# An AdaLN block on eight cores: the modulation rows in halves and quarters, the gate applied last, and four weight units in the first pass

## Chip, cores and metric

One Trainium2 chip, eight cores, one program on all of them, each core with its own 512 of the 4096 tokens (256 of each of two batches). The metric is the device time of the slowest core in microseconds (us), the median of several runs.

## The reference

```python
mod = (_silu(L0_c) @ L0_wmod).reshape(L0_c.shape[0], 6, 1, -1)
sa, ca, ga, sb, cb, gb = (mod[:, 0], mod[:, 1], mod[:, 2], mod[:, 3], mod[:, 4], mod[:, 5])
ga = (2 * (ga >= 0) - 1) * jnp.maximum(jnp.abs(ga), 0.25)   # gb alike
h = _layernorm(x, axis=-1) * (1 + ca) + sa
x = x + ga * _L0_attn_ref(h)
h = _layernorm(x, axis=-1) * (1 + cb) + sb
x = x + gb * _L0_ffn_ref(h, W_gate, W_up, W_down)
```

x is 2 x 2048 x 1024, c is 2 x 1024, wmod 1024 x 6144, the weights of the feed-forward 2752 x 1024. The attention works per feature: for each of the 1024 features the two batches attend to each other (`scores = einsum('lnc,lmc->lnm')` over the 2048 tokens, a 2 x 2 softmax, `msg = einsum('lnm,lmc->lnc')`, and h is added). So what it needs of all tokens are, per feature, sums of the normalised x, of its squares and of the product of the two batches. The feed-forward is `(silu(h Wg) * (h Wu)) Wd`.

## The kernel before

Each core reads all of x and sums it up by itself; nothing passes between cores.

**Pass over x.** Sixteen pairs of tiles (128 tokens of batch 0 and of batch 1, 1024 features each) go through a ring of eight buffers `xt`. For pair i VectorE takes the statistics of both streams (L473, L476), ScalarE the root (L346), VectorE the reciprocal (L486) and `shift` = -mean x rstd, one number per token (L489), and normalises stream 0 in place (L494); ScalarE normalises stream 1 in place (L353) and squares both (L361), except stream 0 of pairs 2, 5, 8, 11, 14, which GpSimd squares (L302), and of pair 15, which VectorE does (L510). GpSimd multiplies the two streams (L307). TensorE sums these over the tokens with a column of ones, `unit`, into two PSUM banks (L741, L749). VectorE's order is statistics(i), then scales(i-1). Pairs 4 and 5 are the core's own tokens: TensorE turns them raw and normalised to features-first (L724), and ScalarE copies them to `x_f` and `xhat_f` (L339), 16 copies in all.

**Modulation.** silu(c) times wmod comes as twelve parts of 512 columns (2 MB each). `modulate(j)` is eight fp32 matmuls (16 passes in the trace), L762; a group of parts collects in one bank, ScalarE or VectorE copies it to SBUF (`mod_rows`, L390, L574), `turn_rows` turns it (L773), and VectorE takes it (L524). Groups have 4, 2, 4 and 2 parts: sa and ca; ga; sb and cb; gb. The first four parts run within or right behind the pass over x, after the sums of pairs 5, 9, 13 and 15. The last group is computed on VectorE during the feed-forward.

**Bridge.** VectorE turns sums and modulation into scores, ScalarE does the exponential (L394), and three coefficients per feature and batch come out, already multiplied by the gate (L587). ScalarE writes `scaled` (L401), VectorE mixes in the other batch (L596), and GpSimd (six tiles) and VectorE (two, L602) add `scaled`. TensorE sums the features for the mean meanwhile (L787), and spreads it to all partitions (L781); VectorE centres (L609), ScalarE squares (L408), then come the variance, its root and inverse (L622), a second spread, and per feature tile k the normalisation (L624), the affine step (L426 on ScalarE, L638 on VectorE), and the split of x into `x_hi` and `x_lo` (L430, L619, L325), since each product of the feed-forward is made of three fp32r matmuls: hi x hi, lo x hi, hi x lo.

**Feed-forward.** 43 weight units (gate and up in turn, 128 rows each) form 22 tiles. ScalarE rounds a unit (L414), VectorE takes the rest (L614; unit 1 on GpSimd, L318); they lie in a ring of five buffers. Tile 0 runs while x_hi comes in (L864, L875, L876); tiles 1 to 21 follow (L891 to L893); tiles alternate between PSUM banks 0, 1 and 2, 3. Tile t needs tile t-2 read out (`h_done`). The down projection (L917 to L920) takes 16 units.

All orders are written out by hand per engine; SyncE issues all loads in its own order, and a load of a ring waits for its buffer.

## Time and profile before

| | us |
|---|---|
| median of 3 runs | 497.21 (496.52 to 554.5) |
| span of the profiled execution, slowest core | 495.2 |
| spans of the eight cores | 491.3 to 495.2 |
| TensorE busy | 448.2 |
| VectorE busy | 248.0 |
| ScalarE busy | 179.7 |
| GpSimd busy | 66.7 |

The profiled execution is given by its span alone, from its first to its last instruction; the median is of other executions and includes what lies around the span. Busy times are of the slowest core and of the whole span. A matmul's duration in the trace overlaps its neighbours': the distance of two starts is what one costs.

### The profile page before, as it was taken

To read this page: it belongs to the slowest core of one execution; us is meant where nothing else is said; L and a number is where in the kernel's file an instruction comes from. 1 tells how busy PE (TensorE), PEld (TensorE's weight loads), DVE (VectorE), ACT (ScalarE), POOL (GpSimd) and SP (SyncE) were. 2 spreads that over 40 slices of the span, in tenths; PEclk is the share of its full clock that TensorE was granted. 3 is DMA by queue.
4 is the path that set the end of the run, shared out by engine and by line. 5 is a ranking of instruction groups with operands and counts; after the bars stand their busy time and mean duration, and the time that the engine had idled before them with its cause. 6 is when DMAs were issued, how large, how long until landed. Compare 5 with 4: busy or idle time off the path is not lost.

```text
span 495.2 us, 5897 instructions; the slowest of 8 cores (491.3 to 495.2 us)
## 1 busy us (share of the span) xinstructions
PE 448.2 (91%) x2424; PEld 330.0 (67%) x2424; DVE 248.0 (50%) x395; ACT 179.7 (36%) x228; POOL 66.7 (13%) x45
## 2 busy tenths in 40 slices
PE   0389588978689999999999999999999999999997
PEld 0134122443468888888888878888888777788775
DVE  2899999497973456614356643343425332322100
ACT  2598777364572322214333222232424121221100
POOL 1357677142320000000000000000000000000000
PEclk9999987997899999999999999999999999999999
DMA  7999999999522222273322224323006334234000
GB/s 219 342 334 338 338 334 345 332 336 337 196 82 90 85 87 85 85 255 120 135 85 86 85 85 145 143 92 130 35 1 234 102 115 135 73 129 138 21 23 21
DMA packets 14140, 78.59 MB, mean 159 GB/s; under 512 B 1824, under 2 KB 1952, under 8 KB 10528
## 3 DMA queue, kind: packets, MB, share of 16 engines
q1 hardware_dynamic: 14112, 78.21, 46.7%
q8 instruction: 19, 0.31, 0.2%
q14 instruction: 9, 0.07, 0.0%
HBM read 76.10 MB, written 2.10 MB: 158 GB/s over the span
## 4 chain that ended last, share of the span: by engine, by line
PE 75%; DVE 8%; ACT 1%; issue 1%; DVEq 0%; ACTq 0%
PE ps L891 15%; PE ps L893 15%; PE ps L892 15%; PE ps L920 8%; PE ps L917 8%; PE ps L919 8%; DVE x_f L596 2%; PE ps L741 1%; PE ps L762 1%; DVE x_raw L638 1%; DVE xd L624 1%; PE ps L773 1%; DVE xd L609 1%; DVE w_lo L614 1%; DVE bn L473 1%
## 5 line engine op out<-in xcount | busy, mean ns | idle before, releaser
L891 PE MATMUL ps<-x_hi,w_hi 128*128 128x512 f32 x328 | 127.9, 390 | 0.8 <-DVE w_lo L614 0.8
L893 PE MATMUL ps<-x_hi,w_lo 128*128 128x512 f32 x328 | 127.6, 389 | 0.0
L892 PE MATMUL ps<-x_lo,w_hi 128*128 128x512 f32 x328 | 127.6, 389 | 0.0
L614 DVE TENSOR_TENSOR w_lo<-w_raw,w_hi 128x1024 fp32r<-128x1024 f32 x42 | 51.4, 1230 | 68.6 <-ACT w_hi L414 68.0
L891 PEld LDWEIGHTS ps<-x_hi,w_hi 128*128 128x128 f32 x328 | 61.6, 188 | 14.7 <-DVE w_lo L614 1.2
L892 PEld LDWEIGHTS ps<-x_lo,w_hi 128*128 128x128 f32 x328 | 61.6, 188 | 12.8
L893 PEld LDWEIGHTS ps<-x_hi,w_lo 128*128 128x128 f32 x328 | 61.6, 188 | 12.7
L920 PE MATMUL ps<-h_hi,d_lo 128*128 128x512 f32 (+1 forms) x176 | 69.3, 394 | 0.0
L917 PE MATMUL ps<-h_hi,d_hi 128*128 128x512 f32 x176 | 69.2, 393 | 0.0
L414 ACT CAST w_hi<-w_raw 128x1024 fp32r<-128x1024 f32 x43 | 45.1, 1054 | 64.0 <-DMA w_raw<-wgu 63.6
L741 PE MATMUL ps<-xt,unit 128*32 128x512 f32 x128 | 37.7, 723 | 32.4 <-ACT sq L361 32.0
L919 PE MATMUL ps<-h_lo,d_hi 128*128 128x512 f32 x168 | 65.4, 389 | 0.0
L649 DVE TENSOR_TENSOR d_lo<-d_raw,d_hi 128x1408 fp32r<-128x1408 f32 x16 | 26.0, 1626 | 61.8 <-ACT d_hi L436 61.7
L441 ACT ACTIVATE h_raw<-ps 128x512 f32<-128x512 f32 (+1 forms) x22 | 13.2, 600 | 92.9 <-PE ps L893 92.9
L436 ACT CAST d_hi<-d_raw 128x1408 fp32r<-128x1408 f32 x16 | 22.0, 1377 | 67.7 <-DMA d_raw<-wdn 67.7
L473 DVE BATCH_NORM_STATS2 bn<-xt 128x6 f32<-128x512 f32 x64 | 39.6, 682 | 11.8 <-DMA xt<-x 10.5
L741 PEld LDWEIGHTS ps<-xt,unit 128*32 128x32 f32 x128 | 8.1, 123 | 54.2 <-issue 54.2
L676 DVE TENSOR_TENSOR h_raw<-ps,h_raw 128x512 f32<-128x512 f32 (+1 forms) x22 | 15.2, 692 | 57.4 <-ACT h_raw L441 57.4
L307 POOL TENSOR_TENSOR cross<-xt 128x1024 f32<-128x1024 f32 x16 | 38.9, 2433 | 33.2 <-ACT xt L353 24.8
L920 PEld LDWEIGHTS ps<-h_hi,d_lo 128*128 128x128 f32 (+1 forms) x176 | 33.0, 187 | 9.4 <-issue 2.8
L917 PEld LDWEIGHTS ps<-h_hi,d_hi 128*128 128x128 f32 x176 | 33.0, 188 | 8.3 <-issue 1.7
L741 PE MATMUL ps<-sq,unit 128*32 128x512 f32 x128 | 37.7, 725 | 0.0
(124 smaller groups left out, 414.5 us busy)
## 6 DMA issues: line engine op xcount, KB each, us to landing
wm<-wmod SPq DMA_DIRECT2D x12, 2048.0 KB, 18.7
w_raw<-wgu SPq DMA_DIRECT2D x42, 512.0 KB, 4.2
xt<-x SPq DMA_DIRECT2D x16, 1024.0 KB, 15.1
d_raw<-wdn SPq DMA_DIRECT2D x16, 704.0 KB, 4.8
out<-x_f SPq DMA_DIRECT2D x8, 256.0 KB, 4.3
w_raw<-wgn SPq DMA_DIRECT2D x1, 512.0 KB, 4.4
eye_t<-eye SPq DMA_DIRECT2D x1, 64.0 KB, 8.1
ct<-cT SPq DMA_DIRECT2D x1, 8.0 KB, 8.4
```

The costliest lines, as they stand in the source:

```text
L307: g.tensor_tensor(cross[i % CROSS_RING][:], xt[i % XRING][:, 0, :], xt[i % XRING][:, 1, :], ALU.mult).then_inc(cross_done, 1)
L414: s.copy(w_hi[m % W_RING][:], w_raw[m % W_RING][:]).then_inc(whi_done, 1)
L473: v.bn_stats(bn[i % 2][:, n, h, :], xt[i % XRING][:, n, h * HALF:(h + 1) * HALF]).then_inc(bn_done, 1)
L614: v.tensor_tensor(w_lo[m % W_RING][:], w_raw[m % W_RING][:], w_hi[m % W_RING][:].bitcast(F32), ALU.subtract).then_inc(w_done, 1)
L649: v.tensor_tensor(d_lo[u % D_RING][:], d_raw[u % D_RING][:], d_hi[u % D_RING][:].bitcast(F32), ALU.subtract).then_inc(d_done, 1)
L741: ins = mm(ps[q * QP:(q + 1) * QP, SUMS[h], :], to_row0, of[:, h * HALF:(h + 1) * HALF], start=i == 0, stop=i == NPAIR - 1 and (q + h) % 2 ...
L891: mm(bank, hi[:, w], x_hi[:, k, :], start=k == 0, stop=False)
L892: mm(bank, hi[:, w], x_lo[:, k, :], start=False, stop=False)
L893: ins = mm(bank, lo[:, w], x_hi[:, k, :], start=False, stop=k == KD - 1)
L917: mm(bank, hi[:, w], h_hi[:, t, :], start=t == 0, stop=False)
L919: mm(bank, hi[:, w], h_lo[:, t, :], start=False, stop=False)
L920: ins = mm(bank, lo[0:n, w], h_hi[0:n, t, :], start=False, stop=t == NTILE - 1)
```

## The change

In the pass over x, streams are no longer normalised by VectorE except in the two own pairs. The sum matmuls read raw stream 0 and take the scale from their weights: `pick` holds per pair 68 columns, with rstd at columns 33 and 65, the negative mean times rstd at 1 and 66, and 1 at column 0. A third sum row thus gathers rstd x (raw product), and a small matmul with `ones` gathers the offset. ScalarE squares raw stream 0 with scale and bias. GpSimd squares stream 1 of seven pairs (1, 3, ..., 13), after the product. No modulation part runs inside the pass.

The columns of wmod are regrouped: first half of sa and ca, second half of both, ga in halves, sb and cb in quarters, gb. Attention is done half by half and leaves out the gate; `att` gets scaled plus mixed; the gate comes later, in `residual`. TensorE takes the gate into the mean's weights (`gate_pad`). Three of the four quarters of sb and cb are computed and turned inside the first pass of the feed-forward, which now holds units 0 to 3 (tiles 0 and 1) in banks 0 to 3. Their low parts are all made by GpSimd. Units are rounded two tiles ahead, with a sixth buffer used once. The place of the own pairs (4 and 5) is the same in both kernels.

```diff
-POOL_SQUARES = (2, 5, 8, 11, 14)
+POOL_SQUARES = (1, 3, 5, 7, 9, 11, 13)
-PART_COUNTS = (4, 2, 4, 2)
+PART_COUNTS = (2, 2, 1, 1, 1, 1, 1, 1, 2)
-AFTER_PAIR = (7, 12)
-AFTER_SUM = (5, 9, 13, 15)
+SLOT_OF_PART = (0, 1, 2, 3, 0, 1, 2, 4, 2, 4, 2, 2)
+EARLY = 4
+SPARE = 5
...
-                v.scalar_tensor_tensor(shift[i % 2][:], mv[i % 2][:, 1, 0:1], -1.0, rstd[i % 2][:, 1:2], ALU.mult, ALU.mult).then_inc(
-                    shift_done, 1)
-                if FIRST_OWN <= i < FIRST_OWN + OWN:
+                for n in range(NB):
+                    if is_own(i) and n == 0:
+                        continue
+                    ins = v.tensor_scalar(pick[:, i, 1 + 65 * n:2 + 65 * n], mv[i % 2][:, n, 0:1], pick[:, i, 33 + 32 * n:34 + 32 * n], -1.0,
+                                          ALU.mult, ALU.mult)
+                ins.then_inc(shift_done, 1)
+                if is_own(i):
...
+                if i in POOL_SQUARES:
+
+                    if i >= 2:
+                        pool.wait_ge(pair_summed, i - 1)
+                    g.tensor_tensor(sq[NB * (i % 2) + 1][:], xt[i % XRING][:, 1, :], xt[i % XRING][:, 1, :], ALU.mult).then_inc(sq_pool, 1)
...
+            def residual(h):
+                for k in range(h * KH, (h + 1) * KH):
+                    for n in range(NB):
+                        ins = v.scalar_tensor_tensor(x_f[:, k, batch(n)], att[:, k, batch(n)], gate[:, 0, n, k:k + 1],
+                                                     x_f[:, k, batch(n)], ALU.mult, ALU.add)
+                    ins.then_inc(x2_done, 1)
...
+            attention(0)
+            attention(1)
+            dve.wait_ge(att_done, KD)
+            dve.wait_ge(x_summed, 1)
+            for h in range(NHALF):
+                take_halves(G_GA + h, 2, h)
+                gate_of(0, half_of(h))
+                dve.wait_ge(gate_done, h + 1)
+                residual(h)
...
                 if k < KD:
                     pe.wait_ge(xhi_done, k + 1)
-                    for m in units_of(0):
+                    for m in range(EARLY):
                         mm(ps[:, m, :], w_hi[m][:, k * P:(k + 1) * P], x_hi[:, k, :], start=k == 0, stop=False)
+                q = k // KQ + 1
+                if q < NQ:
+                    if k % KQ == 0:
+                        modulate(FIRST_PART[G_B + q])
+                    else:
+                        turn_rows(G_B + q)
                 if k == 1:
 
-                    pe.wait_ge(w_lo1_done, 1)
-                    pe.wait_ge(w_done, 1)
+                    pe.wait_ge(w_lo_pool, EARLY)
```

GpSimd's order in the pass over x, pairs 1 to 5, before (`cross` is the product of the two streams, `sq` a square, `xt` the pair's buffer):

```order
14 L307 TENSOR_TENSOR cross_85<-xt_73 128x1024
15 L302 TENSOR_TENSOR sq_80<-xt_74 128x1024
16 L307 TENSOR_TENSOR cross_86<-xt_74 128x1024
17 L307 TENSOR_TENSOR cross_87<-xt_75 128x1024
18 L307 TENSOR_TENSOR cross_84<-xt_76 128x1024
19 L302 TENSOR_TENSOR sq_82<-xt_77 128x1024
20 L307 TENSOR_TENSOR cross_85<-xt_77 128x1024
```

And with the change:

```order
17 L345 TENSOR_TENSOR cross_89<-xt_77 128x1024
18 L350 TENSOR_TENSOR sq_87<-xt_77 128x1024
19 L345 TENSOR_TENSOR cross_90<-xt_78 128x1024
20 L345 TENSOR_TENSOR cross_91<-xt_79 128x1024
21 L350 TENSOR_TENSOR sq_87<-xt_79 128x1024
22 L345 TENSOR_TENSOR cross_88<-xt_80 128x1024
23 L345 TENSOR_TENSOR cross_89<-xt_81 128x1024
24 L350 TENSOR_TENSOR sq_87<-xt_81 128x1024
```

A square stood ahead of every third pair's product; now one stands behind the product of every second pair.

TensorE's order from the last products' sums to the first matmul of the feed-forward, before (`wm` is a modulation part, `mod_rows` its rows to be turned, the last two rows begin the first pass):

```order
120 L762 MATMUL ps<-wm_56,silu_pad 32x512 x8
121 L814 MATMUL ps<-sel_t,stat_rows 128x5 x8
122 L773 MATMUL ps<-sel_t,mod_rows_90 128x8 x4
...
131 L781 MATMUL ps<-sum_f,rows_of 128x128 x4
132 L762 MATMUL ps<-wm_56,silu_pad 32x512 x8
133 L762 MATMUL ps<-wm_53,silu_pad 32x512 x8
134 L787 MATMUL ps<-xsq,unit 32x128 x32
135 L762 MATMUL ps<-wm_54,silu_pad 32x512 x8
136 L781 MATMUL ps<-rstd_f,rows_of 128x128 x4
137 L773 MATMUL ps<-sel_t,mod_rows_92 128x8 x4
138 L864 MATMUL ps<-x_hi,w_hi_67 128x512
```

And with the change:

```order
121 L823 MATMUL ps<-wm_53,silu_pad 32x512 x8
...
123 L875 MATMUL ps<-sel_t,stat_rows 128x5 x8
124 L823 MATMUL ps<-wm_54,silu_pad 32x512 x8
125 L836 MATMUL ps<-sel_t,mod_rows_96 128x4 x4
...
137 L823 MATMUL ps<-wm_55,silu_pad 32x512 x8
138 L850 MATMUL ps<-xsq,unit 32x128 x32
139 L836 MATMUL ps<-sel_t,mod_rows_100 128x2 x4
140 L844 MATMUL ps<-rstd_f,rows_of 128x128 x4
...
144 L922 MATMUL ps<-x_hi,w_hi_73 128x512
145 L823 MATMUL ps<-wm_57,silu_pad 32x512 x8
...
150 L836 MATMUL ps<-sel_t,mod_rows_101 128x2 x4
```

A modulation part now stands between the statistics and the first turn, none between variance and second spread, and the parts of the last three quarters, with their turns, stand inside the first pass.

VectorE's order from the softmax to the centring, before (`prob` the softmax, `coef_pad` the coefficients, L596 the mixing):

```order
108 L569 TENSOR_TENSOR prob<-prob,tmp_146 128x2x8 x2
109 L574 COPY mod_rows_91<-ps 128x512
...
118 L583 TENSOR_TENSOR coef_pad<-tmp_147,tmp_148 128x16
119 L524 COPY mod<-ps 128x16
...
124 L587 TENSOR_TENSOR coef_pad<-coef_pad,gate 128x16 x3
125 L596 SCALAR_TENSOR_TENSOR x_f<-xhat_f,coef_pad,x_f 128x256 x10
126 L602 TENSOR_TENSOR x_f<-x_f,scaled 128x512
127 L596 SCALAR_TENSOR_TENSOR x_f<-xhat_f,coef_pad,x_f 128x256 x6
128 L602 TENSOR_TENSOR x_f<-x_f,scaled 128x512
129 L609 SCALAR_TENSOR_TENSOR xd<-ps,x_f 128x1024 x3
```

And with the change:

```order
104 L637 TENSOR_TENSOR coef<-tmp_154,tmp_155 128x2x4
105 L641 SCALAR_TENSOR_TENSOR att<-xhat_f,coef,att 128x256 x8
106 L573 COPY mod<-ps 128x2x4 x2
...
138 L637 TENSOR_TENSOR coef<-tmp_154,tmp_155 128x2x4
139 L641 SCALAR_TENSOR_TENSOR att<-xhat_f,coef,att 128x256 x8
140 L573 COPY mod<-ps 128x2x4
...
145 L648 SCALAR_TENSOR_TENSOR x_f<-att,gate_pad,x_f 128x256 x8
...
151 L648 SCALAR_TENSOR_TENSOR x_f<-att,gate_pad,x_f 128x256 x8
152 L667 SCALAR_TENSOR_TENSOR xd<-ps,x_f 128x1024 x3
```

The chain that ends in `coef` stands twice (rows 72 to 104 and 106 to 138), the mixing is split in two, and sixteen operations of the residual are new on this engine; the additions of `scaled` are gone from it and from GpSimd.

## Rows read from the trace of the kernel before

**Rows 1.** Busy time of each engine by stage (windows)

```profile
core 7: us, PE busy (x) PEld busy (x) DVE busy (x) ACT busy (x) POOL busy (x), PEclk, DMA share, GB/s
7.80:89.60 81.80, 57.23 (x436) 20.14 (x440) 72.98 (x145) 58.47 (x76) 48.24 (x21) 0.92 1.00 335
89.60:115.80 26.20, 22.67 (x328) 13.01 (x320) 20.94 (x66) 12.46 (x23) 8.96 (x6) 0.93 0.99 334
...
145.30:371.00 225.70, 225.66 (x1002) 186.08 (x1003) 98.96 (x120) 67.30 (x85) 0.00 (x0) 1.00 0.29 105
```

**Rows 2.** Chain of waits: start, us, engine, what

```profile
79.00 3.64 PE ps L741 x16
...
83.63 1.72 PE ps L762 x16
...
89.63 1.72 PE ps L762 x16
91.35 1.88 PE ps L814 x16
93.23 0.91 PE ps L773 x8
94.23 0.27 DVE mod L524 x2
...
98.42 0.70 DVE mod_rows L574
...
115.78 3.50 DVE xd L609 x3
...
124.81 1.09 PE ps L781 x8
...
145.34 0.50 PE ps L891
...
310.06 0.79 PE ps L773 x8
```

**Rows 3.** Timeline of VectorE: start, us, line, operation

```profile
17.86 2.47 DVE L473 BATCH_NORM_STATS2 bn<-xt 128x6 f32<-128x512 f32 x4
...
20.50 0.11 DVE L486 RECIPROCAL rstd<-std 128x2 f32<-128x2 f32 x1
...
34.10 0.15 DVE L486 RECIPROCAL rstd<-std 128x2 f32<-128x2 f32 x1
34.28 1.25 DVE L489 SCALAR_TENSOR_TENSOR shift<-mv,rstd 128x1 f32<-128x1 f32 x1
35.45 0.80 DVE L494 TENSOR_SCALAR xt<-xt,mv,rstd 128x1024 f32<-128x1024 f32 x1
...
76.39 2.47 DVE L473 BATCH_NORM_STATS2 bn<-xt 128x6 f32<-128x512 f32 x4
...
101.76 0.88 DVE L596 SCALAR_TENSOR_TENSOR x_f<-xhat_f,coef_pad,x_f 128x256 f32<-128x256 f32 x2
...
122.81 0.95 DVE L622 RECIPROCAL rstd_f<-std_f 128x128 f32<-128x128 f32 x1 [2.36 <-ACT std_f L417]
...
127.02 1.84 DVE L631 TENSOR_SCALAR cb<-mod 128x16 f32<-128x16 f32 x1
```

**Rows 4.** Timeline of GpSimd

```profile
33.16 2.35 POOL L307 TENSOR_TENSOR cross<-xt 128x1024 f32<-128x1024 f32 x1 [2.33 <-ACT xt L353]
...
51.72 2.35 POOL L307 TENSOR_TENSOR cross<-xt 128x1024 f32<-128x1024 f32 x1 [3.53 <-PE ps L741]
...
80.17 1.90 POOL L302 TENSOR_TENSOR sq<-xt 128x1024 f32<-128x1024 f32 x1 [0.82 <-DVE xt L494]
...
126.50 2.34 POOL L318 TENSOR_TENSOR w_lo<-w_raw,w_hi 128x1024 fp32r<-128x1024 f32 x1 [11.87 <-ACT w_hi L414]
```

**Rows 5.** Timeline of ScalarE in the bridge

```profile
101.76 8.02 ACT L401 ACTIVATE scaled<-xhat_f,coef_pad 128x256 f32<-128x256 f32 x16 [2.65 <-DVE coef_pad L587]
```

**Rows 6.** Timeline of TensorE: the first matmuls of x_hi

```profile
130.30 0.98 PE L864 MATMUL ps<-x_hi,w_hi 128*128 128x512 f32 x2 [3.61 <-ACT x_hi L430]
```

More of the change, by code:

```diff
@@ L133, in build @@
     std = [small(f"std{r}", [NB]) for r in range(2)]
-    rstd = [small(f"rstd{r}", [NB]) for r in range(2)]
-    shift = [small(f"shift{r}", [1]) for r in range(2)]
     rows_of = small("rows_of", [NQUARTER, P])
@@ L187, in batch, with half_of, group_of, w_slot @@
         return slice(n * CC, (n + 1) * CC)
-    def slot_of(part):
-        return GB_SLOT if part >= FIRST_G else part % len(wm_at)
+    def half_of(h):
+        return slice(h * KH, (h + 1) * KH)
     def loads_of(part):
-        return sum(slot_of(i) == slot_of(part) for i in range(part + 1))
+        return sum(SLOT_OF_PART[i] == SLOT_OF_PART[part] for i in range(part + 1))
+    def group_of(part):
+        return max(g for g in range(len(FIRST_PART)) if FIRST_PART[g] <= part)
     def units_of(t):
         return (2 * t, 2 * t + 1) if t < NTILE - 1 else (2 * t,)
+    def w_slot(m):
+        return m if m <= SPARE else (m - SPARE - 1) % W_RING
+    def w_loads(m):
+        return sum(w_slot(i) == w_slot(m) for i in range(m + 1))
+    def w_tile_before(m):
+        return max((i // 2 + 1 for i in range(m) if w_slot(i) == w_slot(m)), default=0)
+    def is_own(i):
+        return FIRST_OWN <= i < FIRST_OWN + OWN
+    def casts_at(t):
+        return [m for m in (2 * t + SPARE, 2 * t + SPARE + 1) if SPARE < m < NUNIT]
     PIECES = KD // 2
@@ L212, in load_part @@
             def load_part(j):
-                before = [i for i in range(j) if slot_of(i) == slot_of(j)]
+                before = [i for i in range(j) if SLOT_OF_PART[i] == SLOT_OF_PART[j]]
                 if before:
@@ L430, in _ @@
                 s.copy(x_hi[:, k, :], x_raw[:, k, :]).then_inc(xhi_done, 1)
-            for m in range(2, W_RING):
+            for m in range(EARLY, SPARE + 1):
                 w_hi_cast(m)
@@ L582, in _, with take_halves @@
-            link(ins)
-            link(v.tensor_tensor(coef[:, 2], w2, w3, ALU.add))
-            take(1)
-            gate_of(0)
-            for i in range(3):
-                ins = v.tensor_tensor(coef[:, i], coef[:, i], gate[:, 0], ALU.mult)
-            ins.then_inc(coef_done, 1)
-            dve.wait_ge(coef_done, 1)
+                of = ps[:, TURNED[group], 0:NCOL * PART_COUNTS[group] * NB]
+                return of.rearrange(rows_first, i=parts, c=cols, n=NB)
+            def take_halves(group, first, h):
+                cols = columns_of(group, PART_COUNTS[group], NCOL, "p (c i n) -> p i n c")
+                for i in range(PART_COUNTS[group]):
+                    ins = v.tensor_copy(mod[:, first + i, :, half_of(h)], cols[:, i])
+                ins.then_inc(taken, 1)
+                dve.wait_ge(taken, group + 1)
@@ L629, in _ @@
             xn_part(0)
[L630 to L632 removed]
             for k in range(KD):
[L634 to L636 removed]
+                if k and k % KQ == 0:
+                    take_quarter(k // KQ)
+                    dve.wait_ge(mod_b_done, k // KQ + 1)
                 dve.wait_ge(xn_done, k + 1)
@@ L846, in _, with gates @@
-            ins.then_inc(mean_done, 1)
+            pe.wait_ge(own_kept, OWN * PIECES)
+            for k in range(KD):
+                ins = over_features(k, row0, x_f, k == 0, False)
+            ins.then_inc(x_summed, 1)
+            modulate(2)
+            modulate(3)
+            turn_rows(1)
+            pe.wait_ge(own_kept, OWN_PIECES)
+            modulate(FIRST_PART[G_GA])
+            turn_rows(G_GA)
+            modulate(FIRST_PART[G_GA + 1])
+            for h in range(NHALF):
+                if h:
+                    turn_rows(G_GA + 1)
+                pe.wait_ge(gate_done, h + 1)
+                for k in range(h * KH, (h + 1) * KH):
+                    pe.wait_ge(att_done, k + 1)
+                    def gates(q):
+                        at = q * P // CC * KD + k
+                        return gate_pad[:, at:at + QP]
+                    ins = over_features(k, gates, att, False, k == KD - 1)
```

522 lines of the change are left out of this document (263 added, 259 removed).

## The prediction

> **What bounds the kernel now.** I read the busy time by stage first [rows 1]. From 145.3 us on TensorE is busy in 225.66 of 225.70 us up to 371 us: whatever starts that stream earlier, or takes a matmul out of it, is worth its full time, and nothing else in it is. Before it stand two stages that TensorE doesn't bound. In the pass over x (7.8 to 89.6 us) VectorE is busy 73.0 of 81.8 us. In the bridge (89.6 to 115.8 us) it is busy 20.9 of 26.2 us. The chain of waits [rows 2] gives the milestones: last sum matmul done at 89.63, first turned modulation copied at 94.23, centring at 115.78, and from the timelines first matmul of x_hi at 130.30 [rows 6], second tile at 145.34 [rows 2]. So the question is by how much each of these five moves, and how much TensorE work lies behind the fourth.
>
> **Term 1, the pass over x.** Fourteen of sixteen pairs lose the normalisation of stream 0 on VectorE, 0.80 us each [rows 3], and the tiny `shift` operation is written in another form. The rows of one pair show what the old form costs: asked for at 34.28 it ends at 35.53, while the reciprocal just ahead of it takes 0.15 us [rows 3]. GpSimd's product of the two streams runs from 33.16 to 35.51 [rows 4]: `shift` (two tensors in, one element) stood behind it, the reciprocal (one in) didn't. The new form has one tensor in and one element. The nearest rows disagree: the reciprocal with one input isn't held, but a tensor-by-scalar of 128x16 at 127.02 takes 1.84 us and ends with GpSimd's 126.50 to 128.84 [rows 3, 4]. I take it as not held, like the reciprocal; held is a rival below.
>
> By the Trainium skill, "SBUF — State Buffer", section "Who interferes with whom", a VectorE instruction with one SBUF input contends with GpSimd only in a two-port mode, and "VectorE: DVE Perf Modes", "What auto-detection actually checks", wants even (or equal) outermost non-unit dimensions for that. The held 128x16 row agrees; a 1-element operand has no such dimension and would go free, which is the reading taken, and no run here shows it yet. By the opposite reading the time would be that of rival A.
>
> Unheld, VectorE's cycle is the 2.64 us from the statistics at 17.86 to the reciprocal at 20.50, 0.18 for that and 0.2 for the two tiny ones and the handover: about 3.05 us, against (76.39 - 17.86)/13 = 4.5 us a pair before [rows 3]. But GpSimd now squares seven streams instead of five, each directly behind a product: 2.35 + 1.89 + 2.35 us for two pairs [rows 4] is 3.3 us a pair, so it takes over the pace. It can't start that pace early: in pairs 4 to 7 ScalarE copies the own rows, each odd pair's sums on TensorE now also await a GpSimd square, and the copies await turns queued behind those sums. Before, pair 7's product began at 51.72 [rows 4]; I step through the queues and take 52.7, with 49.5 if no square is waited for. From there nine products and four squares: 9 x 2.36 + 4 x 1.88 = 28.8, so GpSimd ends at 81.5, its last square at 76.8. Behind that square come the sums of pairs 13, 14 and 15 and their products; before, the same work took from 79.00 to 89.63 less 1.72 for a modulation part among it, 8.9 us [rows 2]. End: 85.5 instead of 89.63, **-4.1**. Bounds -10 (ScalarE and TensorE never wait) and +6.
>
> **Term 2, to the first modulation taken.** Before, 89.63 to 94.23: a part (1.72), the statistics (1.88), the rows turned (0.91). Now a second part (1.72) stands ahead of the turn, and the copy of its rows on ScalarE (0.6; VectorE's of that size is 0.70; before, it lay under the statistics) with its handover: 7.2 us instead of 4.6, **+2.6**.
>
> **Term 3, the bridge on VectorE.** Before, 94.23 to 115.78 = 21.55 us. The coefficient chain without the row copy of 0.70 [rows 2] takes 94.23 to 99.9, some 5.1 us; its operations have 128x16 elements and cost handover, not elements, so each half costs the same 5.1, paid twice. The scaled tiles come from ScalarE, 16 in 8.02 us [rows 5], 1.0 us a feature tile, and VectorE's two mixing operations take 0.40 each (two end after 0.88) [rows 3], so a half is 1.1 + 3 x 1.0 + 0.8 = 4.9, plus 0.6 where ScalarE copies rows inside the first half. Then come gates (five dependent small operations at the chain's pace, 1.15) and residual, sixteen new operations of the mixing's shape: 2 x (1.15 + 8 x 0.40) = 8.7. Sum 5.1 + 5.5 + 5.1 + 5.0 + 8.7 + 0.5 until the spread mean is there = 29.9, **+8.4**. What is saved is GpSimd's contention inside the old mixing; it is already in the 21.55. Bounds +6 and +10.
>
> **Term 4, centring to first matmul.** Before 14.5 us. The modulation part that TensorE ran between variance and spread is gone: the reciprocal at 122.81 takes 0.95, yet the spread started only at 124.81 [rows 2, 3]. Two units' rounding and the held 1.84 [rows 3] leave VectorE's path too, though GpSimd's four weight subtractions (4 x 2.35 from the end of the residual) can hold one operation. From 115.78 to the reciprocal stay 7.0; then 1.0 for it, 1.3 for the spread (1.09 and handover), 0.7 for the normalisation (as the row copy of the same 128x512 at 98.42) and the 1.44 from the end of the tiny operation (128.86) to 130.30 [rows 2, 3, 6]: 11.5 with handover, **-3.0**, bounds -3.5 and -1.
>
> **Term 5, the first pass.** Before 15.04 us for 48 matmuls, which at 0.2275 each (225.70 us hold 984 of them and two small groups [rows 1]) would be 10.9: 4 us of waiting. Now 92 matmuls at 0.2275 and four at 0.45 (the first two took 0.98 [rows 6]), three modulation parts (1.72) and three turns (0.8 [rows 2]): 22.7 + 5.2 + 2.4 = 30.3, and 0.7 until the first bank is read, which tile 2 must await. Less two units that leave the stream (48 x 0.2275 = 10.9): 20.1 against 15.0, **+5.1**. TensorE is now the bound of this pass, so parts that lay in its idle time lie in its busy time. Bounds +3 (turns cheaper) and +7 (a stall at the first reloaded weights). Rounding two tiles ahead gives nothing: tiles 1 to 21 have no idle to recover [rows 1].
>
> Sum: -4.1 + 2.6 + 8.4 - 3.0 + 5.1 = +9.0 us. The profiled span is 495.2 us; the median of the runs is 497.21, 2.0 above, which I take as what lies around the span: 504.2 and **506.2 us**.
>
> **Rivals.** A, the tiny operation is still held. In an odd pair the first of the two gets in between GpSimd's product and square and the second waits for the square: cycles of 3.9 and 5.8 us in turn, 4.85 instead of 3.3 over the last eight pairs, +12 less some overlap: the pass ends near 95, total about 516. For it: rows at 34.28 and 127.02; against it: the reciprocal. B, the other side: the pass keeps VectorE's 3.05 us. That holds if the own rows cost ScalarE and TensorE no waiting, so that GpSimd works without a gap from pair 0 (16 products and 7 squares are 51 us [rows 4]; begun at about 18.5, after the statistics of 17.86 [rows 3], they end at 70, with the tail 73 to 75). Then term 1 is -15 to -16 and the total 494 to 495, not slower than before. It decides once pair 7's product begins before 43 us. Against it: the sixteen copies of the own rows stand in ScalarE's queue ahead of the roots that VectorE awaits. C, every term at its low bound (-10 + 2.6 + 6 - 3.5 + 3 = -1.9): 495; rows speak neither for nor against, but all five would have to err one way. D, the first pass waits for its parts: the eleventh of twelve is asked for only when TensorE has used the one before; 2.1 MB at the 334 GB/s of [rows 1] take 6.3 us, and the pass gives it some 10 before the part is used: covered, else +3, 509.
>
> **How the numbers follow.** Forecast 0.66, A 0.13, B 0.11, C 0.05, D 0.05. What a measurement tells from no change is 2%, 9.9 us: 487.3 to 507.2. The forecast lies 1 us inside, with some 4 us of spread from terms 1 and 3, so 0.26 of its 0.66 is beyond; with A and most of D slower has 0.42, same 0.52, and 0.06, out of B and C, is left for a pass over x and a bridge so short together that all is won back and 2% more. The range 495 to 517 takes in A, C and the edge of B.
>
> **What would show it.** Right: the new tiny operation under 0.25 us beside a running product; GpSimd without gaps from pair 7; last sum near 85; two coefficient chains of 5 us each; centring near 122; TensorE nearly gapless from about 134 to the end with some 31 us for the first four units. Wrong: a last sum before 78 or after 92; a chain per half that costs much less than 5 us; or idle time in the old stream that I didn't see.

## The result, and the profile after

The changed kernel takes 511.52 us (510.49 to 511.6, 4 runs) beside 496.87 us for the kernel before on the same chip: a ratio of 1.029, 95% interval 1.027 to 1.031. It is slower. The forecast was 506.2 us in a range of 495 to 517: the sign of the sum was right, its size over 5 us too small (+9.0 predicted, +14.6 measured), and the largest single chance, 0.52, had gone to "within 2%"; slower had 0.42.

Core 7 is again the slowest: its span is 509.8 us, that of the others 504.5 to 509.8. Busy time by stage of the changed kernel (windows, core 7; the stages are those of [rows 1], with the bridge cut at the centring and the first pass shown):

```profile
core 7: us, PE busy (x) PEld busy (x) DVE busy (x) ACT busy (x) POOL busy (x), PEclk, DMA share, GB/s
8.20:87.80 79.60, 52.75 (x388) 19.49 (x392) 52.41 (x144) 57.76 (x75) 51.01 (x23) 0.89 0.83 274
87.80:125.50 37.70, 29.40 (x289) 16.57 (x282) 24.62 (x121) 17.93 (x31) 1.16 (x1) 0.76 0.93 333
125.50:136.50 11.00, 7.64 (x97) 3.98 (x94) 8.12 (x13) 6.44 (x10) 8.17 (x4) 0.81 0.50 193
136.50:170.90 34.40, 33.89 (x169) 22.06 (x169) 15.80 (x33) 13.53 (x21) 0.00 (x0) 0.93 0.24 92
170.90:385.70 214.80, 214.80 (x954) 177.10 (x955) 95.73 (x117) 64.50 (x82) 0.00 (x0) 1.00 0.32 117
```

The third busy column, VectorE, is what the change was made on: 52.4 us of a pass of 79.6 where it was 73.0 of 81.8 [rows 1]. Twenty microseconds of work left that engine, and the pass got 2 us shorter. Below it stands a bridge of 37.7 us where there were 26.2.

The chain of waits of the changed kernel, start, us, engine, what, at the milestones of [rows 2]:

```profile
85.05 1.93 PE ps L799 x16
86.97 0.86 PE ps L807 x8
87.83 1.72 PE ps L823 x16
89.87 1.78 PE ps L875 x16
91.65 1.90 PE ps L823 x16
93.57 0.59 ACT mod_rows L424
94.21 1.07 PE ps L836 x8
...
103.83 1.88 PE ps L836 x8
...
116.77 3.26 DVE x_f L648 x8
...
125.47 3.50 DVE xd L667 x3
```

The last sum (L807) ends at 87.83, the second part (L823) stands ahead of the first turn (L836), the turn of the second half comes only at 103.83, and the residual (L648) is on the way to the centring at 125.47.

The five terms, for core 7 and as the mean of the eight cores (each from the starts of the same instructions in that core's timelines):

| term | predicted | core 7 | mean of cores |
|---|---|---|---|
| 1, end of the last sums | -4.1 | -1.8 | -1.8 (87.1 to 85.3) |
| 2, to the first modulation taken | +2.6 | +3.0 | +2.9 |
| 3, to the centring | +8.4 | +8.5 | +7.5 (22.5 to 29.9) |
| 4, to the first matmul of x_hi | -3.0 | -3.5 | -2.7 (13.7 to 11.0) |
| 5, first pass, less two units | +5.1 | +8.4 | +8.5 |
| sum | +9.0 | +14.6 | +14.3 |

Behind the first pass 349.86 us became 338.94 on core 7: 10.92 less, two units, as counted. Nothing else changed there, and the sum of the terms is the whole difference of the spans (495.2 to 509.8).

TensorE in the first pass of the changed kernel (timeline):

```profile
136.47 2.05 PE L922 MATMUL ps<-x_hi,w_hi 128*128 128x512 f32 x4 [2.27 <-ACT x_hi L479]
138.45 3.37 PE L823 MATMUL ps<-wm,silu_pad 128*32 128x512 f32 x16
141.74 1.19 PE L922 MATMUL ps<-x_hi,w_hi 128*128 128x512 f32 x4
142.77 0.95 PE L836 MATMUL ps<-sel_t,mod_rows 128*128 128x2 f32 x8
...
146.68 1.92 PE L823 MATMUL ps<-wm,silu_pad 128*32 128x512 f32 x16
...
170.86 0.50 PE L952 MATMUL ps<-x_hi,w_hi 128*128 128x512 f32 x1 [0.51 <-DVE h_raw L731]
```

The same sixteen passes of a modulation part take 3.37 us at 138.45 and 1.92 at 146.68, and the same four matmuls 2.05 at 136.47 and 1.19 at 141.74. TensorE came in at the lower of its two levels: the granted clock is 0.81 in the stage ahead, 0.93 in this one and 1.00 behind it.

### The profile page after: what moved, and what is told of

Its sections match the earlier page's. It is cut to its first block, busy times and chain, and to the rows that moved or that the text cites. A ratio compares the mean times of both kernels' runs of the same rounds, so it can differ in the third digit from the quotient of the medians.

```text
span 509.8 us, 5835 instructions; the slowest of 8 cores (504.5 to 509.8 us)
## 1 busy us (share of the span) xinstructions
PE 459.2 (90%) x2402; PEld 335.7 (66%) x2402; DVE 227.9 (45%) x459; ACT 181.7 (36%) x234; POOL 63.6 (12%) x43
## 4 chain that ended last, share of the span: by engine, by line
PE 77%; ACT 7%; DVE 4%; issue 4%; POOL 4%; DMA 2%; SPq 0%; DVEq 0%; POOLq 0%; ACTq 0%
PE ps L952 14%; PE ps L954 14%; PE ps L953 14%; PE ps L981 8%; PE ps L978 8%; PE ps L980 7%; POOL cross L345 4%; PE ps L823 2%; DMA xt<-x 2%; PE ps L799 2%; PE ps L922 2%; ACT xt L385 2%; PE ps L936 1%; ACT att L433 1%; PE ps L937 1%
## 5 line engine op out<-in xcount | busy, mean ns | idle before, releaser
L952 PE MATMUL ps<-x_hi,w_hi 128*128 128x512 f32 x312 | 121.8, 390 | 0.5 <-DVE h_raw L731 0.5
L954 PE MATMUL ps<-x_hi,w_lo 128*128 128x512 f32 x312 | 121.5, 389 | 0.0
L953 PE MATMUL ps<-x_lo,w_hi 128*128 128x512 f32 x312 | 121.4, 389 | 0.0
L672 DVE TENSOR_TENSOR w_lo<-w_raw,w_hi 128x1024 fp32r<-128x1024 f32 x39 | 47.6, 1225 | 73.2 <-ACT w_hi L454 72.5
L799 PE MATMUL ps<-xt,pick 128*32 128x512 f32 x120 | 37.2, 717 | 34.1 <-ACT sq L400 25.5
L952 PEld LDWEIGHTS ps<-x_hi,w_hi 128*128 128x128 f32 x312 | 58.6, 188 | 13.7 <-DVE h_raw L731 0.9
L954 PEld LDWEIGHTS ps<-x_hi,w_lo 128*128 128x128 f32 x312 | 58.6, 188 | 12.2
L953 PEld LDWEIGHTS ps<-x_lo,w_hi 128*128 128x128 f32 x312 | 58.6, 188 | 12.1
L799 PEld LDWEIGHTS ps<-xt,pick 128*32 128x32 f32 x120 | 8.0, 123 | 53.2 <-issue 51.2
```

What stands on the lines that cost most here:

```text
L672: v.tensor_tensor(w_lo[w_slot(m)][:], w_raw[w_slot(m)][:], w_hi[w_slot(m)][:].bitcast(F32), ALU.subtract).then_inc(w_done, 1)
L799: ins = mm(ps[q * QP:(q + 1) * QP, SUMS[h], :], rows, of[:, h * HALF:(h + 1) * HALF], start=i == 0, stop=i == NPAIR - 1 and (q + h) % 2 == 1)
L952: mm(bank, hi[:, w], x_hi[:, k, :], start=k == 0, stop=False)
L953: mm(bank, hi[:, w], x_lo[:, k, :], start=False, stop=False)
L954: ins = mm(bank, lo[:, w], x_hi[:, k, :], start=False, stop=k == KD - 1)
```

## The experiments

Twelve kernels ran. For e1 to e4 the kernel before took 496.8 us on the same chip; e5 to e12 had another chip, on which it took 503.9 and 504.1 us. The added time sits in the long stream, where the granted clock is lower (0.94 on core 3 of e12, 1.00 on that core of the kernel before on the first chip): in the kernels that have this stream in the changed form it takes 341 to 349 us there, with another value on each core, where it took 338.9 on every core. So results of e5 to e12 are read by their ratio to the kernel before and by stages, and differences of 1 or 2 us in their whole time tell little. The stages, as means over the eight cores in us:

| kernel | last sum | term 2 | term 3 | term 4 | first pass |
|---|---|---|---|---|---|
| before | 87.1 | 4.86 | 22.5 | 13.7 | 15.05 |
| changed | 85.3 | 7.78 | 29.9 | 11.0 | 34.4 |
| e1 | 85.9 | 4.84 | 23.7 | 13.4 | 15.05 |
| e2 | 86.6 | 5.28 | 23.7 | 13.6 | 15.0 |
| e3 | 86.6 | 4.78 | 22.2 | 22.1 | 25.0 |
| e4 | 85.0 | 7.78 | 29.9 | 11.0 | 24.95 |
| e5 | 87.3 | 4.81 | 22.6 | 14.8 | 28.9 |
| e6 | 83.5 | 7.78 | 29.9 | 11.1 | 34.3 |
| e7 | 84.9 | 7.78 | 31.8 | 11.0 | 33.5 |
| e8 | 87.7 | 3.94 | 30.0 | 11.0 | 34.4 |
| e9 | 85.1 | 7.78 | 29.9 | 16.2 | 32.1 |
| e10 | 86.6 | 5.25 | 26.1 | 11.0 | 34.0 |
| e11 | 87.0 | 4.81 | 23.3 | 13.7 | 15.0 |
| e12 | 87.3 | 4.81 | 23.1 | 13.6 | 13.8 |

**The pass over x.** e1 takes the kernel before and gives its tiny operation the form with one tensor in:

```diff
-v.scalar_tensor_tensor(shift[i % 2][:], mv[i % 2][:, 1, 0:1], -1.0, rstd[i % 2][:, 1:2], ALU.mult, ALU.mult)
+v.tensor_scalar(shift[i % 2][:], mv[i % 2][:, 1, 0:1], rstd[i % 2][:, 1:2], -1.0, ALU.mult, ALU.mult)
```

> The kernel before with one operation rewritten: the shift of one element per token as tensor-by-scalar (mean times rstd times -1) instead of scalar-tensor-tensor with two tensors. My theory: the new form isn't held behind GpSimd, as the profile after shows 0.33 us for two of them; in before the sixteen take 11.4 us against 2.9 us at their shortest, so 8.5 us of VectorE's time in a pass that VectorE bounds go, less what the 0.80 us normalisation right behind it then waits for the same GpSimd operation. If the whole hold merely moves to that normalisation: 0 to -1 us (496 to 497). If it goes: -6 to -8 us (489 to 491).

Measured 1.001 (0.9995 to 1.003): no gain in the whole time. Its timeline on VectorE:

```profile
33.35 0.21 DVE L489 TENSOR_SCALAR shift<-mv,rstd 128x1 f32<-128x1 f32 x1
33.48 1.66 DVE L494 TENSOR_SCALAR xt<-xt,mv,rstd 128x1024 f32<-128x1024 f32 x1
```

And on GpSimd:

```profile
32.24 2.35 POOL L307 TENSOR_TENSOR cross<-xt 128x1024 f32<-128x1024 f32 x1 [2.34 <-ACT xt L353]
```

The tiny operation now ends inside the product (0.21 us where it took 1.25 in [rows 3]), and the normalisation behind it takes 1.66 instead of 0.80; the product ends at 34.6. In this pair the hold moved to the next operation that can be held. Over the whole pass most of it moved, not all: by the mean of the cores the sixteen tiny operations take 3.4 us instead of 10.6, the sixteen normalisations 20.5 instead of 17.4, and VectorE's square of pair 15 takes 3.3 instead of 1.2, so 5.2 of the 7.2 us come back. The last sum comes 1.2 us earlier, and the bridge, in which nothing was changed, is 1.2 us longer. There TensorE waits for a modulation part that isn't loaded yet (core 3):

```profile
94.59 3.55 PE L762 MATMUL ps<-wm,silu_pad 128*32 128x512 f32 x16 [1.93 <-DMA wm<-wmod]
```

The untouched bridges of before, e3, e5, e11 and e12 spread from 22.2 to 23.3 us, so this loss is hardly clear of their spread. In the changed kernel the normalisation is gone in fourteen pairs; of the two in the own pairs one meets no product (0.81 us at 32.99), and the other is held beside GpSimd's work from 33.83 on (core 7):

```profile
36.62 1.97 DVE L541 TENSOR_SCALAR xt<-xt,mv,pick 128x1024 f32<-128x1024 f32 x1
...
59.49 0.34 DVE L535 TENSOR_SCALAR pick<-mv,pick 128x1 f32<-128x1 f32 x2
```

At 59.49 GpSimd runs two products from 58.32 to 63.0, and both tiny operations are done in 0.34 us. That is the rule of the Trainium skill, "SBUF — State Buffer", section "Who interferes with whom", by which only VectorE's use of the port pair that it shares with GpSimd makes it wait; with "VectorE: DVE Perf Modes", "What auto-detection actually checks", a one-element operand is not such a use. Every row here agrees: 0.21 us for one element, 1.66 and 1.97 for 128x1024 and 1.84 for 128x16 [rows 3].

e2 puts the changed kernel's pass (raw stream 0, scale in `pick`, seven squares) into the kernel before, with the modulation parts still inside it and the old bridge behind it (of the rest only the small matmul for the offset is new).

> The kernel before with only the pass over x of the kernel after (pick, tiny operations, seven squares on GpSimd behind the products, no normalisation of stream 0 outside the own pairs); modulation parts stay inside the pass, bridge and first pass as before. My theory: term 1 measured alone. After ended the pass 1.8 us earlier; here three modulation parts sit in TensorE's idle time and keep its clock up, so the pass ends 0 to 4 us earlier than 89.6: total 493 to 497. Rival: the pass over x hides a gain of more than 8 us that the parts' order spoils: below 489.

Measured 1.002 (1.001 to 1.003), where I had expected a gain. The last sum comes 0.5 us earlier by the mean, which can't be told from the spread of the kernels with the old pass (before, e3, e5, e11 and e12: 86.6 to 87.3), and the bridge is 1.2 us longer, as in e1. On core 3 VectorE's copy of the gate's rows waits 1.72 us for TensorE, and TensorE 0.62, 1.29 and 0.78 us for the loads of parts; the DMA share is at 0.96 to 1.02 through the pass. A faster pass has no faster modulation to meet.

e6 leaves the changed kernel as it is but for GpSimd's squares:

```diff
-POOL_SQUARES = (1, 3, 5, 7, 9, 11, 13)
+POOL_SQUARES = (2, 5, 8, 11, 14)
```

> The changed kernel with GpSimd squaring stream 1 of five pairs (2, 5, 8, 11, 14) instead of seven; ScalarE takes the two more. My theory of the prediction, that GpSimd's squares directly behind the products set the pace from pair 7 on: two squares less (2 x 1.88) and no square to wait for in most odd pairs let the last sum end 2 to 3.5 us earlier, time 508 to 509.5. Rival, which the trace of the changed kernel suggests: ScalarE and TensorE hold each other up (2.2 to 2.5 us waits of ScalarE for pair sums), and ScalarE now has 2.3 us more work: last sum at 87.8 or later, time 511 to 513.5.

The last sum comes at 83.5 by the mean of cores (80.8 to 86.2), 1.8 us earlier than in the changed kernel and 1.4 to 1.6 earlier than in e4, e7 and e9, which have the same pass, in spite of some 2 us more work on ScalarE. The ratio is 1.028 (1.025 to 1.032), which on this chip can't be told from the changed kernel's 1.029. So seven squares cost some 1.4 to 1.8 us more than five by the milestone, a little less than expected; that the whole time follows isn't shown.

e8 puts the first two parts back into the pass, behind the sums of pairs 9 and 13:

```diff
+AFTER_PAIR = (7, 12)
+AFTER_SUM = (9, 13)
...
                 sums(i)
+                if i in AFTER_SUM:
+                    modulate(AFTER_SUM.index(i))
...
-            modulate(0)
...
-            modulate(1)
             turn_rows(0)
```

> The changed kernel with its first two modulation parts back in the pass over x, behind the sums of pairs 9 and 13, their loads behind the loads of pairs 7 and 12 as in the kernel before. My theory: the term for the part ahead of the turn falls away, 2 x 1.72 us less between last sum and first turn of rows, the DMA engines' idle share of 0.3 to 0.5 from 40 to 70 us is used, and TensorE's granted clock in the pass rises from 0.89 towards 0.92: time 506.5 to 508.5. Rival: in the pass each part delays the sums that ScalarE's squares wait for, so that the pass ends later by what the bridge saves: last sum at 90 to 91.5, time 510 to 512.

Term 2 falls by 3.8 us, and the last sum comes 2.4 us later: 1.4 us of the 3.8 stay, ratio 1.027 (1.024 to 1.030). The DMA engines are at 0.99 in the pass instead of 0.83. The rival was closer: a part in the pass delays the sums by more than half its own time. The empty DMA time in the changed kernel's pass cost nothing by itself: no wait of TensorE for a part stands in that kernel's trace, on any core, up to the end of the first pass.

**The bridge.** e7 works out the coefficients once, for all 1024 features:

```diff
-            attention(0)
-            attention(1)
+            attention()
...
+                take_halves(0, 0, 0)
+                take_halves(1, 0, 1)
```

> The changed kernel with the attention's coefficients worked out once for all 1024 features, when both halves of sa and ca are there; gate last, quarters and first pass as they are. The step of the prediction: each half pays the chain of 4.7 us, so one chain saves 4.7 us and a restart of the scaled tiles, and the late start costs nothing: 505 to 508. Rival: the first half's chain and tiles lie beside the modulation of the second half (its rows are taken only at 105.74 in the changed kernel, whatever VectorE does), so the one chain ends at about 110.3, as the second one did, and then come eight tiles of 1.0 us instead of four: mixing ends at 119 to 120 instead of 115.7 and the time is 514 to 516. Under the rival halving is worth 3.5 to 4 us and is no loss.

Term 3 is 31.8 us, 1.9 longer than with halves; ratio 1.031 (1.028 to 1.034). VectorE in e7 (core 4):

```profile
92.83 0.24 DVE L569 COPY mod<-ps 128x8 f32<-128x8 f32 x2 [3.04 <-PE ps L832]
99.88 0.24 DVE L569 COPY mod<-ps 128x8 f32<-128x8 f32 x2 [6.81 <-PE ps L832]
...
109.50 4.82 DVE L638 SCALAR_TENSOR_TENSOR att<-xhat_f,coef,att 128x256 f32<-128x256 f32 x10 [0.58 <-ACT att L433]
```

One chain is saved, and VectorE waits 6.81 us for the second half's rows and for ScalarE's tiles behind them. Halving pays for the chain that it doubles. Both expectations had the size wrong (the one -5, the other +4); the second had the mechanism.

e10 is e7 with all four parts of sa and ca inside the pass, behind the sums of pairs 5, 9, 13 and 15:

```diff
+AFTER_SUM = (5, 9, 13, 15)
...
-            modulate(1)
             turn_rows(0)
+            turn_rows(1)
...
-            modulate(2)
-            modulate(3)
-            turn_rows(1)
```

> The changed kernel with all four parts of sa and ca back in the pass over x (behind the sums of pairs 5, 9, 13 and 15, as before) and the attention whole; GpSimd squares, gate last, quarters and first pass stay. With the attention whole and its parts outside, first modulation taken to centring took 31.8 us, 7.05 of them a wait for the second half's rows. My theory: that wait is what the missing parts cost, so here it takes 24.5 to 25.5; last sum to first modulation 5.2 to 6.2 instead of 7.78; the pass ends 1.5 to 3 us later than the changed kernel's. Together 4 to 6 us less than the changed kernel: ratio 1.017 to 1.021. The step of the prediction (a chain of 5.1 paid twice) gives the same sign but is priced in e7 already and found absent. Rival: the DMA stream sets the bridge, since parts for the gate then arrive as late as before: ratio 1.026 or above.

Term 3 is 26.1 us, term 2 5.25, the last sum at 86.6; ratio 1.016 (1.013 to 1.020). That is just under the expected 1.017 to 1.021; term 3 fell by 5.7 from e7, where 6.3 or more was expected. So parts that are no longer ready when the pass ends cost 5.7 us, of which the halves win 1.9 back. Of the growth of term 3 from 22.5 to 29.9 us that is 3.8, and 3.6 remain with the gate last, give or take the spread of the old bridge (22.2 to 23.7 in e1 to e3, e5, e11 and e12). The gate's own work in the changed kernel:

```profile
115.75 0.17 DVE L573 COPY mod<-ps 128x8 f32<-128x8 f32 x1
116.77 3.26 DVE L648 SCALAR_TENSOR_TENSOR x_f<-att,gate_pad,x_f 128x256 f32<-128x256 f32 x8
119.94 0.16 DVE L573 COPY mod<-ps 128x8 f32<-128x8 f32 x1
120.95 3.26 DVE L648 SCALAR_TENSOR_TENSOR x_f<-att,gate_pad,x_f 128x256 f32<-128x256 f32 x8
```

From 115.75 to 124.21 it is 8.5 us. That more than half of it was won back elsewhere (no additions of `scaled`, no product of the coefficients with the gate, mixing in the pace of ScalarE's tiles) follows from the 3.6, and was not taken apart by a run of its own.

**The first pass.** e4 takes the three parts, their turns and their loads out of it; the later quarters use the first one's sb and cb, so that part of the computation is left out:

```diff
-                q = k // KQ + 1
-                if q < NQ:
-                    if k % KQ == 0:
-                        modulate(FIRST_PART[G_B + q])
-                    else:
-                        turn_rows(G_B + q)
```

> The kernel after without the three modulation parts and turns inside the first pass, and without their loads; the later three quarters of sb and cb take the values of the first. That leaves out part of the computation. My theory: the pass shrinks by three parts (1.9 us each, the first 3.4 at the lower clock), three turns (0.8) and the dearer first matmul behind each: 8 to 9 us, 502.5 to 503.5. Rival: x_hi comes too slowly anyway, so that TensorE waits instead: less than 5 us saved (506 and up).

Measured 1.011 (1.008 to 1.013), 9.4 us less than the changed kernel; the first pass takes 24.95 us instead of 34.4, everything else stays. Three parts with their turns cost 9.5 us, where the prediction had 5.2 + 2.4. And four units without them cost 24.95 less 10.9, 14.1 us, where two cost 15.05: sharing is worth 1.0 us.

e9 keeps TensorE busy ahead of the first pass, with nine matmuls that nothing reads:

```diff
+            spare(4)
             spread(RSTD, rstd_f, inv_done)
+            spare(5)
```

> The changed kernel with nine idle-time matmuls more on TensorE that nothing reads: four (fp32, 512 columns) ahead of the second spread and five behind it, where TensorE waits for VectorE and ScalarE. My theory of the mis-sized first pass: 1.65 us of it is the first part inside it at the lower clock (3.37 us instead of 1.72) and 0.9 the first four matmuls (2.05 instead of 1.19). If TensorE comes warm into the pass, it takes 31.5 to 32.5 us instead of 34.4, with centring and first x_hi where they were: the ratio to before falls from 1.029 to 1.024 to 1.026. Rival: the clock stays low in spite of the spare matmuls, or they stand in the way of the second spread: pass 34 or more, ratio 1.029 or above.

TensorE in e9 (core 2):

```profile
130.56 3.62 PE L917 MATMUL ps<-xsq,unit 128*32 128x512 f32 x8
134.11 1.16 PE L844 MATMUL ps<-rstd_f,rows_of 128*128 128x128 f32 x8
135.20 4.48 PE L917 MATMUL ps<-xsq,unit 128*32 128x512 f32 x10
139.61 1.20 PE L929 MATMUL ps<-x_hi,w_hi 128*128 128x512 f32 x4
140.74 1.92 PE L823 MATMUL ps<-wm,silu_pad 128*32 128x512 f32 x16
```

The first four matmuls take 1.20 us and the first part 1.92, the granted clock of the pass is 1.00 instead of 0.93, and the pass takes 32.1 us instead of 34.4: the 2.3 us of the lower clock are real. But a spare matmul took 0.9 us, not the 0.24 of one of a part (there eight of them go to four groups of columns in turn; the spares all went to one), and the nine don't fit into the waits. Term 4 grew by 5.2 us, and the whole is slower: 520.7 and 521.9 us beside 504.1, a ratio of 1.034 where the changed kernel has 1.029. The clock is shown as the cause of these 2.3 us, and this cure costs more than the ill.

e3 takes the kernel before and gives it the shared first pass and the rounding two tiles ahead, with the modulation parts where they were:

```diff
-                    for m in units_of(0):
+                    for m in range(EARLY):
...
             s.copy(sum_f[:], ps[:, VAR, 0:P]).then_inc(sum_kept, 1)
+            w_hi_cast(0)
+            w_hi_cast(1)
```

> The kernel before with four weight units in the first pass, rounding two tiles ahead and the later columns of gb, but all modulation parts where they were and only GpSimd making the low parts of the first four units. My theory: four units alone cost nothing, the three parts inside the pass do. TensorE's waits inside the old first pass (4.1 us) go, 0.9 us stall at tile 2 comes: -1 to -4 us (493 to 496). Rival: sharing the pass is itself what costs (reloads, GpSimd's low parts holding VectorE): +3 us or more (500 and up).

Measured 1.015 (1.012 to 1.017), a miss. ScalarE in e3 (core 5):

```profile
122.74 1.04 ACT L414 CAST w_hi<-w_raw 128x1024 fp32r<-128x1024 f32 x1 [13.97 <-DMA w_raw<-wgu]
124.02 1.04 ACT L414 CAST w_hi<-w_raw 128x1024 fp32r<-128x1024 f32 x1 [0.24 <-DMA w_raw<-wgu]
124.97 2.95 ACT L428 ACTIVATE xsq<-xd 128x1024 f32<-128x1024 f32 x3
```

The two roundings that I had put ahead of the centred squares waited 14 us for their weights, with the squares behind them. That is the place, not the sharing: the first pass takes 25.0 us, which less the two units (10.9) is 14.1, as in e4. e5 puts the four roundings behind the variance root:

```diff
-            w_hi_cast(0)
-            w_hi_cast(1)
...
             w_hi_cast(0)
             keep_rows(2)
-            w_hi_cast(3)
+            for m in range(1, EARLY):
+                w_hi_cast(m)
```

> The kernel before with the four units of the first pass, as in e3_four_units_only, but the four roundings stand behind the variance root on ScalarE and no longer ahead of the centred squares. My theory: e3 lost 7.8 us because ScalarE waited 14 us for the weights' DMA with the squares behind it; its first pass itself took 24.4 us for 96 matmuls, which less two units (10.9) is 13.5 against 15.04 before. So here the first matmul of x_hi falls at 130.3 to 132, the pass gains about 1.5, and the time is 494.5 to 497.5 (ratio 0.995 to 1.001). Rival: the four units' weights land too late in any order (the DMA engines are at 0.99 until 116 us); then the first matmul of x_hi comes at 134 or later and the time is 500 or more. Rival 2: the cost is in the shared pass itself: then it stays above 502.

1.012 (1.009 to 1.014), a miss again. Term 4 is back at 14.8, but the pass takes 28.9 us. VectorE in e5 (core 3):

```profile
125.90 1.86 DVE L642 TENSOR_SCALAR cb<-mod 128x16 f32<-128x16 f32 x1
127.80 2.38 DVE L646 TENSOR_SCALAR x_raw<-xd,cb,mod 128x256 f32<-128x256 f32 x1
...
130.92 2.03 DVE L631 TENSOR_TENSOR x_lo<-x_raw,x_hi 128x512 fp32r<-128x512 f32 x1
```

Beside GpSimd:

```profile
125.38 7.02 POOL L339 TENSOR_TENSOR w_lo<-w_raw,w_hi 128x1024 fp32r<-128x1024 f32 x3 [0.27 <-ACT w_hi L414]
```

GpSimd's low parts of the weights run while VectorE makes the first x_hi and hold three of its operations for 5.0 us more than they take alone (0.17, 0.41 and 0.69 in other rows of these kernels). The first two lie ahead of the first matmul of x_hi, in term 4; in the pass TensorE waits for the second x_hi, 0.96 us on core 3 and 3.0 on core 1:

```profile
132.37 2.08 PE L870 MATMUL ps<-x_hi,w_hi 128*128 128x512 f32 x4 [2.97 <-ACT x_hi L443]
```

The granted clock is 0.50 in the first 8 us of the pass on core 3 and 0.92 behind them, where e3 came to 1.00 (core 0). In the changed kernel the roundings stand ahead of the squares, the weights are there by then, and GpSimd (8.2 us busy in the stage of 11.0) works beside the centring and the variance, done when the first x_hi is made. So the shared pass gained 1.0 us in e3 and e4, where the weights' work was out of its way. How much of the 28.9 are the holds and how much is the lower clock wasn't separated.

**Two edits to the kernel before.** The rows of before suggested them. e11 rounds unit 1 ahead of the row copy:

```diff
             w_hi_cast(0)
-            keep_rows(2)
             w_hi_cast(1)
+            keep_rows(2)
```

> The kernel before with one line moved: ScalarE rounds unit 1 ahead of the copy of the last modulation rows and not behind it. In the trace of before GpSimd's subtraction for that unit runs from 126.50 to 128.84 and holds VectorE's 128x16 operation at 127.02 for 1.84 us, with every x_hi behind it. Theory: the rounding ends at 124.7, GpSimd runs 124.8 to 127.2, the operation takes 0.4 us, and the first matmul of x_hi starts 1.4 us earlier: ratio 0.996 to 0.998. Rival (e1): the hold moves to another operation, or ScalarE's copy comes late: ratio 0.999 to 1.001.

Measured 0.9965 (0.994 to 0.999). On core 5 the operation held before takes 0.62 us instead of 1.84, and on cores 5 and 6 term 4 is 12.4 us, 0.9 below the shortest of before. On core 3 the rounding waits for the weights and drags the row copy with it:

```profile
125.94 1.04 ACT L414 CAST w_hi<-w_raw 128x1024 fp32r<-128x1024 f32 x1 [1.43 <-DMA w_raw<-wgu]
126.90 0.58 ACT L390 COPY mod_rows<-ps 128x512 f32<-128x512 f32 x1
```

The mean of term 4 is unchanged at 13.7. The interval is just below 1, but the stages don't show where 1.8 us would come from; I leave this as not settled. e12 adds to it that VectorE takes the low parts of x itself:

```diff
-DVE_LO = (0, 2, 4, 6)
+DVE_LO = (0, 1, 2, 3, 4, 5, 6)
```

> As e11, and VectorE takes the low parts of feature tiles 0 to 6 itself, where GpSimd took 1, 3 and 5 before. In the trace of before VectorE's affine operation takes 1.10, 1.34 and 1.67 us (two of them) beside those on GpSimd, and 0.40 alone; taking one itself costs 0.60. Theory: two feature tiles cost VectorE 3.04 us instead of 3.38, the first pass gets 0.8 to 1.2 us shorter (15.04 to about 14), and the ratio is 0.993 to 0.996. Rival: ScalarE's 1.24 us a tile and the handovers bound the pass: ratio as e11.

Measured 1.000 (0.998 to 1.003). Its first pass does what was expected: 13.8 us instead of 15.05, on every core 13.7 to 14.0, and the affine operation takes 0.40 to 0.41 us on every core and for every feature tile. The kernel before had some of them held beside GpSimd's low parts of x (core 7; GpSimd works from 135.00 to 136.29):

```profile
135.09 1.34 DVE L638 TENSOR_SCALAR x_raw<-xd,cb,mod 128x256 f32<-128x256 f32 x1
```

In e12:

```profile
129.44 0.40 DVE L638 TENSOR_SCALAR x_raw<-xd,cb,mod 128x256 f32<-128x256 f32 x1
```

The whole time doesn't show it: the long stream took 354 to 361 us on the cores of this chip, where it took 349.8 in the run of the kernel before, a spread more than five times the gain. Neither e11 nor e12 is a version shown to beat the kernel before.

## Why the prediction was right and wrong

**Term 1, mis-sized: -4.1 predicted, -1.8 measured.** The tiny operation is not held, as taken, and rival A fell by that row. That GpSimd "takes over the pace" from pair 7 was half right. GpSimd in the changed kernel:

```profile
48.83 2.38 POOL L345 TENSOR_TENSOR cross<-xt 128x1024 f32<-128x1024 f32 x1 [3.85 <-ACT xt L385]
54.16 2.35 POOL L345 TENSOR_TENSOR cross<-xt 128x1024 f32<-128x1024 f32 x1 [2.94 <-ACT xt L385]
...
68.81 2.37 POOL L345 TENSOR_TENSOR cross<-xt 128x1024 f32<-128x1024 f32 x1 [1.57 <-ACT xt L385]
...
82.79 2.37 POOL L345 TENSOR_TENSOR cross<-xt 128x1024 f32<-128x1024 f32 x1 [0.90 <-ACT xt L385]
```

Pair 7's product began at 54.16 instead of 52.7, and two gaps of 1.57 and 0.90 us followed where none was counted; its last product ended at 85.16, not 81.5. The step that failed is "from there nine products and four squares" as a sum without waits: ScalarE's normalisation stood ahead of them, behind squares that waited for TensorE. Of the 2.3 us by which the last sum came too late on core 7, 1.5 are pair 7's later start and 1.3 the stretch from there to the end of the last square; the tail behind it was 0.4 shorter than counted. ScalarE's timeline of the changed kernel:

```profile
41.88 1.06 ACT L394 ACTIVATE sq<-xt 128x1024 f32<-128x1024 f32 x1 [2.49 <-PE ps L799]
...
45.38 2.06 ACT L371 COPY xhat_f<-ps 128x512 f32<-128x512 f32 x4 [2.44 <-PE ps L781]
```

And TensorE in turn waits for GpSimd's square:

```profile
73.18 1.07 PE L799 MATMUL ps<-xt,pick 128*32 128x512 f32 x2 [3.58 <-POOL sq L350]
```

With VectorE out of the way ScalarE, TensorE and GpSimd wait for each other in a ring (square, sum, buffer free, square). e6 shows that GpSimd's two more squares are 1.4 to 1.8 us of it. TensorE's lower clock is a further part: the stream sums that begin at 73.18 take 3.4 us, and the next, from 77.42, 1.7. But the kernel before has such a sum too (3.64 us at 79.00 [rows 2]), and no run changed the clock of the pass alone (0.89 against 0.92), so what it adds to the difference is open. What the 1.8 us that were won consist of is seen from e2, e8 and e10: the new pass with the parts inside ends within the spread of the old one, and putting two or four parts back costs 2.4 and 1.3 us. So most of the 1.8 us is the parts' leaving.

**Term 2, right.** +2.6 predicted, +2.9; the offset's small matmul (0.33 us on core 7) is the greater part of the rest.

**Term 3, right in its sum, wrong in one of its reasons.** Core 7 has 30.07 us where the working gave 29.9. The mean of the cores has +7.5, since core 7 had the shortest bridge before. But "each half costs the same 5.1, paid twice" read the second chain as added time. e7 removed it and the bridge grew by 1.9 us, because in e7 the second half's rows come 7 us behind the first's; in the changed kernel the first chain and its mixing fill that wait. What costs is that the parts come late (3.8 us, e10) and the gate last (3.6 net). The clock has a share that no term had: the turn of the second half takes 1.88 us at 103.83 where the first took 1.07, with a granted clock of 0.76 in this stage, 0.93 before. So the agreement of the sum is in part luck; a sum that comes out right is no proof of its terms.

**Term 4, right.** -3.0 predicted, -2.7 by the mean and -3.5 on core 7; the part between variance and spread and the held operation are gone, and the term is 11.00 to 11.01 on every core.

**Term 5, mis-sized: +5.1 predicted, +8.5 measured.** That TensorE is the bound of this pass was right (33.9 of 34.4 us busy), and the parts' place in it was the right mechanism. The working had 30.3 + 0.7 = 31.0 us for the pass, and it took 34.4. By the distance of starts on core 7 the three parts took 7.0 us instead of 5.2, the first of them 3.29 and the others 1.85 each: the step that failed priced all three at 1.72, the first also at the upper level. The first four matmuls, priced at 1.8, took 1.98. So of the 2.3 us of lower clock that e9 shows, 1.4 (the first part) were left out, and most of the 0.9 of the first four matmuls was in the sum. The three turns (2.4 us) and the wait for the first bank (0.67) came as counted. The other 92 matmuls took 22.3 us instead of 20.9: five that follow a part or a turn cost 0.32 to 0.34 us instead of 0.23, and four of the groups of four 1.03 to 1.14 instead of 0.91. Why isn't shown. Rival D, a wait for parts from memory, didn't come: the first pass has no such wait.

The whole forecast missed by 5.6 us, 2.3 from term 1 and 3.3 from term 5 on core 7. Rival B fell by its own test (pair 7's product at 54.16, not before 43), and C with terms 2, 3 and 5. The split of the chances rested on a forecast 1 us inside the 2% bound with a spread of 4 us. Both misses went the same way, since both took a stage for a sum of durations read where TensorE and its neighbours were busy.

## What to carry to other kernels

Work taken from the busiest engine of a stage is worth what the next ring of waits leaves of it: here the last sum came 1.8 us earlier for 20 us of VectorE's time, most of it because parts had left the pass, and more than that was paid back by parts that no longer had a pass to hide in. A matmul that is moved out of idle time into a stream costs its duration at the clock that TensorE has there, and whether the stream starts warm is read from the granted clock of the stage ahead. When a chain of small operations is doubled, ask what the first copy runs beside before counting it twice; and a hold by GpSimd is only gone if no operation behind the one that was freed can be held in its place.
